# Graph, attention and gated recurrence on one core: fp16 value-and-rest node products in layers two and three, and a first layer woven into the building of the count matrix

### Which function is being tuned?

```python
xn = _layernorm(x)
# graph: three times
m = concatenate([h[dst], h[src] - h[dst]], -1) @ W + b
h = relu(segment_sum(m, dst) / maximum(cnt, 1))          # W: 512 x 256
graph = concatenate([xn, h1, h2, h3], -1) @ Wf + bf       # Wf: 1024 x 256
# attention
q = softmax(q, axis=-1) * SCALE;  k = softmax(k, axis=nodes)
a = einsum('de,nd->ne', einsum('nd,ne->de', k, v), q) @ Wout
mix = (a - mean(a)) * rsqrt(var(a) + eps) * gamma
x = x + graph + mix
# recurrence over the rows of layernorm(x), gates from U_*, V_*, b_*
c_new = h * c + i * g;  h_new = o * tanh(c_new);  x = x + h_new
```

### What does the change do?

The first layer's node products are no longer a stage of their own: each of the 20 tiles is placed before one of the 35 windows of counts, and its value and rest are taken in the same places of ScalarE's and VectorE's programs. The attention's normalization leaves VectorE: GpSimd subtracts the mean and multiplies by gamma, ScalarE scales, and TensorE adds the tile to the node product with an identity. The count products move to four other banks.

For the second and third layer ScalarE writes `h` scaled as fp16, VectorE writes its fp16 rest and splits the weights likewise, and the node products and the `Wd` products are three fp16 products (value x value, value x rest, rest x value) in place of one fp32 product. The node products of these layers and of the last stage go over four banks. The diff is cut to its core; declarations, semaphore names and the load order are left out.

```diff
-        gam = early(D)
+        gam = tmp[:, 1, 0:D]
...
-        att = kraw
+        att = yp32[:, 0:NT * D].rearrange("p (t n) -> p t n", t=NT)
...
+        h16 = hT[:, :, :].rearrange("p k n -> p (k n)").bitcast(FP16) \
+            .rearrange("p (k c q n) -> p k c q n", k=KH, q=2, n=CW)
+        Wcat16 = [Wcat[:, b, :, :].rearrange("p k n -> p (k n)").bitcast(FP16)
+                  .rearrange("p (k q n) -> p k q n", k=KH, q=2) for b in range(2)]
+        Wd16 = [Wd[:, b, :, :].rearrange("p k n -> p (k n)").bitcast(FP16)
+                .rearrange("p (k q n) -> p k q n", k=KH, q=2) for b in range(2)]
+        rounded = squares[:, :].bitcast(FP16)
...
+        def y_bank(l, t):
+            return ps[t % 2] if l == 0 else ps[(0, 1, 6, 7)[t % 4]]
...
+        def tiles_ahead(n):
+
+            return [t for t in range(NT) if n % SU == 0 and t * (NU // SU) // NT == n // SU]
...
+                pool.wait_ge(S["att_stats"], t + 1)
+                nc.gpsimd.tensor_scalar(att[:, t, :], att[:, t, :], stat[:, t, 0:1], None, ALU.subtract) \
+                    .then_inc(S["att_n"], 1)
+                pool.wait_ge(S["att_n"], 2 * t + 1)
+                nc.gpsimd.tensor_tensor(att[:, t, :], att[:, t, :], gam, ALU.mult).then_inc(S["att_n"], 1)
...
+            def first_part(l, t):
+                n = l * NT + t
+                act.wait_ge(S["y_done"], n + 1)
+                nc.scalar.activation(Yp[:, t, 0, :], y_bank(l, t)[:, 0:D], ACT.Identity, scale=y_scale[:, l:l + 1]) \
+                    .then_inc(S["y_hi"], 1)
+
+            def scale_attention(t):
+                act.wait_ge(S["att_n"], 2 * t + 2)
+                nc.scalar.activation(att[:, t, :], att[:, t, :], ACT.Identity, scale=rstd[:, t:t + 1]) \
+                    .then_inc(S["att_scaled"], 1)
+
+            act.wait_ge(S["scale_ready"], 1)
+            act.wait_ge(S["att_rstd"], 1)
+            scale_attention(0)
+            scale_attention(1)
+            for n in range(NU):
+                for t in tiles_ahead(n):
+                    first_part(0, t)
+                    if t + 2 < NT:
+                        scale_attention(t + 2)
+                act.wait_ge(S["counts_done"], n + 1)
+                nc.scalar.copy(AT[:, :, n * UG * G:(n + 1) * UG * G].rearrange("p s (g d) -> p s g d", d=G),
+                               ps[2 + n % 4][:, 0:UG * US].rearrange("p (g s d) -> p s g d", g=UG, s=NT)) \
+                    .then_inc(S["counts_stored"], 1)
...
+                        if l == LAYERS - 1:
+                            nc.scalar.activation(hT[:, k, c0:c0 + CW], tmp[:, k, :], ACT.Relu) \
+                                .then_inc(S["h_done"], 1)
+                            continue
+                        nc.scalar.activation(h16[:, k, c, 1, :], tmp[:, k, :], ACT.Relu,
+                                             scale=h_scale_f[:, l + 1, 0:1])
+                        nc.scalar.activation(tmp[:, k, :], tmp[:, k, :], ACT.Relu,
+                                             scale=h_scale_f[:, l + 1, 0:1]).then_inc(S["h_hi"], 1)
...
+            def split_weights(l):
+
+                dve.wait_ge(S["wf_loaded", l], 16)
+                for raw, parts in ((Wcat[:, l % 2], Wcat16[l % 2]), (Wd[:, l % 2], Wd16[l % 2])):
+                    n = raw.shape[2]
+                    vals = rounded[:, 0:KH * n].rearrange("p (k n) -> p k n", k=KH)
+                    step(nc.vector.tensor_copy(vals, raw))
+                    for k in range(KH):
+                        step(nc.vector.tensor_tensor(parts[:, k, 0, :], raw[:, k, :], vals[:, k, :], ALU.subtract))
+                    step(nc.vector.tensor_copy(parts[:, :, 1, :], vals))
+                nc.vector.nop().then_inc(S["w_split"], 1)
...
+                step(nc.vector.tensor_tensor(y_scale[:, l:l + 1], scale_f[:, l, 0:1], h_scale_f[:, l, 1:2], ALU.mult))
...
+                if l + 1 < LAYERS:
+                    power_below(bound[:, 0:1], h_scale[:, l + 1, :])
...
-                    nc.vector.scalar_tensor_tensor(out=Yp[:, t, 1, :], in0=ps[t % 2][:, 0:D],
-                                                   scalar=scale_f[:, l, 0:1], in1=Yp[:, t, 0, :],
+                    nc.vector.scalar_tensor_tensor(out=Yp[:, t, 1, :], in0=y_bank(l, t)[:, 0:D],
+                                                   scalar=y_scale[:, l:l + 1], in1=Yp[:, t, 0, :],
                                                    op0=ALU.mult, op1=ALU.subtract).then_inc(S["y_lo"], 1)
                 else:
                     dve.wait_ge(S["y_done"], n + 1)
-                dve.wait_ge(S["att_added"], t + 1 if l == 0 else NT)
                 if l > 0:
                     dve.wait_ge(S["cat_added"], n + 1 - NT)
-                nc.vector.tensor_tensor(X[:, t, :], X[:, t, :], ps[t % 2][:, D:2 * D], ALU.add) \
-                    .then_inc(S["cat_added"], 1)
+                if 0 < l < LAYERS:
+                    nc.vector.scalar_tensor_tensor(out=X[:, t, :], in0=y_bank(l, t)[:, D:2 * D],
+                                                   scalar=h_scale_f[:, l, 1:2], in1=X[:, t, :],
+                                                   op0=ALU.mult, op1=ALU.add).then_inc(S["cat_added"], 1)
+                else:
+                    nc.vector.tensor_tensor(X[:, t, :], X[:, t, :], y_bank(l, t)[:, D:2 * D], ALU.add) \
+                        .then_inc(S["cat_added"], 1)
                 if l == LAYERS:
 
                     dve.wait_ge(S["cat_added"], n + 1)
...
-            for t in range(NT + 1):
-                if t < NT:
-                    nc.vector.scalar_tensor_tensor(out=att[:, t, :], in0=att[:, t, :], scalar=stat[:, t, 0:1],
-                                                   in1=gam, op0=ALU.subtract, op1=ALU.mult) \
-                        .then_inc(S["att_n"], 1)
-                if t:
-                    dve.wait_ge(S["att_n"], t)
-                    nc.vector.scalar_tensor_tensor(out=X[:, t - 1, :], in0=att[:, t - 1, :],
-                                                   scalar=rstd[:, t - 1:t], in1=X[:, t - 1, :],
-                                                   op0=ALU.mult, op1=ALU.add).then_inc(S["att_added"], 1)
-                    second_part(0, t - 1)
-
+            def h_rests(l, c):
+
+                for k in range(KH):
+                    dve.wait_ge(S["h_hi"], (l * NC + c) * KH + k + 1)
+                    nc.vector.tensor_tensor(h16[:, k, c, 0, :], tmp[:, k, :], h16[:, k, c, 1, :], ALU.subtract) \
+                        .then_inc(S["h_done"], 1)
...
+                if n:
+                    for t in tiles_ahead((n - 1) * SU):
+                        second_part(0, t)
+            for t in tiles_ahead(NU - SU):
+                second_part(0, t)
...
+                        if l < LAYERS and t == 1:
+                            h_rests(l - 1, NC - 1)
...
+                        if l:
+                            nc.vector.scalar_tensor_tensor(out=tmp[:, k, 0:w], in0=ps[4 + k][:, 0:w],
+                                                           scalar=h_scale_f[:, l, 1:2], in1=tmp[:, k, 0:w],
+                                                           op0=ALU.mult, op1=ALU.add).then_inc(S["t2_done"], 1)
...
+                    if l + 1 < LAYERS and c + 1 < NC:
+                        h_rests(l, c)
...
+                    if l + 1 < LAYERS and c == 3:
+                        split_weights(l + 1)
...
-            def y_tiles(l):
+            def node_weights(l):
 
                 if l < LAYERS:
-                    pe.wait_ge(S["wcat_loaded", l], 16)
+                    pe.wait_ge(S["w_loaded", l], 32)
                 pe.wait_ge(S["wf_loaded", l], 16)
                 if l < LAYERS:
                     pe.wait_ge(S["scale_ready"], l + 1)
+                    if l:
+                        pe.wait_ge(S["w_split"], l)
+
+            def y_tile(l, t):
+
+                n = l * NT + t
+                if l and t * P % CW == 0:
+                    pe.wait_ge(S["h_done"], ((l - 1) * NC + t * P // CW + 1) * KH)
+                if l:
+                    pe.wait_ge(S["cat_added"], max(n - 3, NT))
+                elif t >= 2:
+                    pe.wait_ge(S["cat_added"], t - 1)
+                if l == 0:
+                    pe.wait_ge(S["att_scaled"], t + 1)
+                    for k in range(KH):
+                        nc.tensor.matmul(ps[t % 2][:, :], hT[:, k, col(t)], Wcat[:, 0, k, :],
+                                         start=(k == 0), stop=False, skip_group_check=True)
+                    ins = nc.tensor.matmul(ps[t % 2][:, D:2 * D], ident[:, :], att[:, t, :], start=False, stop=True,
+                                           skip_group_check=True)
+                elif l < LAYERS:
+                    c, j = divmod(t * P, CW)
+                    for k in range(KH):
+                        for h_part, w_part in ((1, 1), (1, 0), (0, 1)):
+                            ins = nc.tensor.matmul(y_bank(l, t)[:, :], h16[:, k, c, h_part, j:j + P],
```

(99 more changed lines are left out.)

### What does the profiler show before the change?

How to read it: one execution, slowest core, us unless ns; L and a number is a source line. 1 busy time by engine, 2 the same in 40 slices (tenths; PEclk the granted TensorE clock), 3 DMA queues, 4 the chain that set the end, 5 groups by cost and what they waited for, 6 DMA issues and landing times.

```text
span 1342.2 us, 38478 instructions
## 1 busy us (share of the span) xinstructions
PE 1147.3 (85%) x13655; PEld 771.3 (57%) x13655; DVE 822.4 (61%) x2667; ACT 419.9 (31%) x1687; POOL 25.5 (2%) x47
## 2 busy tenths in 40 slices
PE   4878886689999999999988888557988999799996
PEld 2446644554444444344455666446877888688884
DVE  5657789984433132412286777666777777777775
ACT  2214435730012001201035555443333333333331
POOL 1004000000000000000000000000000000000000
PEclk9988996569999999999988888655555555555555
DMA  7000000000000000000000000000000000000002
GB/s 203 1 1 0 1 0 17 1 1 0 1 8 9 0 8 1 0 0 9 8 24 1 0 0 0 1 1 1 0 1 3 0 0 0 2 2 0 0 0 78
DMA packets 14755, 12.97 MB, mean 10 GB/s; under 512 B 2168, under 2 KB 14428, under 8 KB 14684
## 3 DMA queue, kind: packets, MB, share of 16 engines
q1 hardware_dynamic: 14684, 11.99, 3.0%
HBM read 9.43 MB, written 2.56 MB: 9 GB/s over the span
## 4 chain that ended last, share of the span: by engine, by line
PE 48%; DVE 31%; ACT 13%; issue 7%; DVEq 1%; DMA 0%; ACTq 0%
PE bank L1387 19%; PE bank L1202 9%; DVE Yp L1114 8%; PE bank L1479 6%; DVE Yp L1124 6%; DVE rz L950 5%; ACT Yp L634 5%; ACT Yp L629 4%; PE bank L1407 4%; PE bank L1438 3%; ACT Yp L627 2%; PE bank L1456 1%; PE bank L1287 1%; DVE Yp L1129 1%; DVE AT L1083 1%
## 5 line engine op out<-in xcount | busy, mean ns | idle before, releaser
L1387 PE MATMUL bank<-AT,Yp 128*128 (+2 forms) x1200 | 258.2, 377 | 2.4 <-DVE Yp L910 2.4
L1479 PE MATMUL bank<-Yp,rz 128*128 128x32 f16 x3744 | 155.0, 187 | 92.4 <-DVE Yp L1129 50.2
L1456 PE MATMUL bank<-AT,ident_h 128*128 (+1 forms) x1878 | 203.2, 225 | 1.2 <-DVE AT L1083 1.2
L1479 PEld LDWEIGHTS bank<-Yp,rz 128*128 128x128 f16 x3744 | 123.6, 103 | 135.2 <-DVE Yp L1129 71.7
L1387 PEld LDWEIGHTS bank<-AT,Yp 128*128 (+1 forms) x1200 | 117.5, 98 | 144.4 <-issue 10.6
L1114 DVE TENSOR_TENSOR_SCAN Yp<-Yp 128x128 f32<-128x128 f32 x312 | 132.6, 425 | 93.9 <-ACT Yp L629 90.1
L1465 PE MATMUL bank<-Yp,rz 128*128 (+1 forms) x4800 | 175.7, 189 | 0.0
L1456 PEld LDWEIGHTS bank<-AT,ident_h 128*128 128x128 f16 x1878 | 150.7, 105 | 19.3 <-issue 1.4
L1465 PEld LDWEIGHTS bank<-Yp,rz 128*128 128x128 f16 x4800 | 156.7, 105 | 6.2
L627 ACT ACTIVATE Yp<-bank 128x64 f32<-128x64 f32 x312 | 70.7, 227 | 208.5 <-PE bank L1479 208.4
L1029 DVE SCALAR_TENSOR_TENSOR tmp<-bank,scale,rz 128x512 f32<-128x512 f32 (+1 forms) x30 | 20.9, 738 | 187.2 <-PE bank L1387 187.2
(11 more groups left out here) (201 smaller groups left out, 1195.1 us busy)
## 6 DMA issues: line engine op xcount, KB each, us to landing
out<-X SPq DMA_DIRECT2D x4, 512.0 KB
X<-in_x SPq DMA_DIRECT2D x3, 640.0 KB, 5.8
Wcat<-in_L_gnn_Wf SPq DMA_DIRECT2D x4, 256.0 KB, 4.1
AT<-in_L_mix_Wqkv SPq DMA_DIRECT2D x1, 768.0 KB, 8.6
Wcat<-in_L_gnn_W SPq DMA_DIRECT2D x3, 256.0 KB, 4.8
Wd<-in_L_gnn_W SPq DMA_DIRECT2D x3, 256.0 KB, 5.3
AT<-in_src SPq DMA_DIRECT2D x1, 640.0 KB
AT<-in_dst SPq DMA_DIRECT2D x1, 640.0 KB
```

What stands on the lines that cost most here:

```text
L1387: ins = nc.tensor.matmul(ps[base + k][:, 0:w], lhs, rhs, start=start and part == 0, stop=stop and part == 1)
L1456: nc.tensor.matmul(ps[2 * g + u % 2][:, 0:GW], ident_h[:, :], part, start=q == 0, stop=False, skip_group_check=True)
L1479: ins = nc.tensor.matmul(bank[:, o:o + CH], Vhi[:, k, col(b)], chunks(new_h[u % 2], 1, shift)[:, k], start=False, stop=k == KH - 1, skip_g ...
```

### What were the times without the change?

| | us or share |
|---|---|
| median of three runs | 1344.66 |
| the profiled execution | 1343.88 |
| its span | 1342.2 |
| TensorE busy | 1147.3 (85%) |
| VectorE busy | 822.4 (61%) |
| ScalarE busy | 419.9 (31%) |
| GpSimd busy | 25.5 (2%) |

### What did the forecast say?

The prediction took VectorE as the woven first stage's bound, TensorE as the layers'. First stage 17, node products 17 and Wd products 8 us sum to 42 us, so 1302 us, 8 in 10 between 1290 and 1324.

### Faster or slower?

Change in run time: -3.3%.

| | before | after |
|---|---|---|
| median, us | 1344.14 (4 runs) | 1299.26 (4 runs, 1296.84 to 1301.39) |
| ratio of the times | | 0.9668, 95% interval 0.9647 to 0.9689 |
| span of the profiled execution | 1342.2 | 1297.1 |
| TensorE busy, us | 1147.3 | 1109.1 |
| VectorE busy, us | 822.4 | 831.2 |

The account below looks back on a forecast made before the run.

Parts of the forecast that it names:

- The first stage: First layer's node products and counts, 176 to 283.7 us: about 90 us in place of 107, gain about 17 us.
- The step: First stage: two of four VectorE operations a tile, about 16 us, leave; 16 + 73 us stay, TensorE's 35 us hide under it.
- the 80% that had been forecast: Woven first stage: TensorE near 80% busy, with some 44 us at full clock plus counts of about 30, clock near 1.
- The strongest rival: First stage: weave drops TensorE to half clock, 138 us in place of 107, whole kernel 1351 us; chance of slower 0.03.
- The node products of layers two and three: Node stages of layers two and three: six fp16 products, 1.30 us a tile, 26 us for twenty; gain 8.4 us each.
- The price of 0.216 us: Layers two and three: one fp16 product of 512 columns costs 17.27/80 = 0.216 us, read from the profile before.
- the waiting for banks: Node stages of layers two and three: 1 to 1.5 us of waiting for the first banks, on top of 26 us.
- The `Wd` products: Layers two and three: from 3.43 to 2.6 us a chunk, ten chunks, gain 8 us.
- The added VectorE work: Layers two and three: rests of h and split of the weights fall in chunks where VectorE is mostly idle; no time given.
- The rest of the kernel: The recurrence and the last node stage: forecast to stay as they were.

### Why was the prediction right?

The prediction was 1302 us with a range of 1290 to 1324; the measured median is 1299.26 us.

**The main cause: TensorE's first node products now run under VectorE's one-hot rows, and in the later layers TensorE has fewer passes to make over enough banks.** In the profiled executions the first gives 19.7 us (the layers' sum starts at 268.5 in place of 288.2 us) and the second 25.8 us (13.0 and 12.8 us for the second and third layer). The first layer's own sum adds 0.5 and the rest of the kernel takes back 0.9. Both the mechanism and the sizes were forecast; the part that the extra banks play was not.

**The first stage was forecast at 17 us, by VectorE's sum; it gave 19.7.** The step was: two of four VectorE operations a tile leave, what stays is 16 + 73 us, and TensorE fits under it. VectorE was indeed busy without a break from 182 to 265 us, and TensorE was busy 56.0 of the 70 us from 190 to 260, the 80% that had been forecast. Runs that undo either half show that it takes both. With the attention's work moved off VectorE but the node products still a stage of their own, the kernel took 1333.19 us, 34 us more than with both, and its sum over the edges started 15 us later than in the kernel before: TensorE was full for 46 us, then VectorE for 73. With the weave but the attention's work on VectorE it took 1314.88 us, and its sum started only 1.4 us earlier than before: VectorE's own sum, 73 us of one-hot rows and 20 tiles of 1.6 us, was the length of the stage, 105.2 us. The 2.7 us over the forecast are mostly the size of one term: the rest and the sum of a tile were taken as half of VectorE's 32.5 us in the old stage, 0.8 us a tile and 16 us in all, but the halves are not equal. They take 0.40 and 0.33 us from start to start, 0.73 together, and the attention's two operations 0.92 (in the run that has them back). Only 19 of the 20 tiles come before the last build, so the term was 13.9 us. With 35 x 2.09 us of builds that is 87.0 us, where the forecast had about 90; a wait of 0.2 us and one build that took 0.5 longer bring it near the 87.9 from 176.99 to 264.89 us. From there to the first edge product it took 3.6 us in place of 4.5, with the 20 products that take the nodes' degrees at full clock (1.27 us in place of 2.28), and the stage began 0.9 us later. Tenths mean little here: in two other runs with the same woven first stage the sum started at 267.5 and 269.6 us, against 268.5.

**The strongest rival, that the weave would drop TensorE to half clock and make it the bound, did not happen.** The granted clock (full is 2.4 GHz, half 1.2) was 1.00 from 190 to 260 us. It did fall to 0.50 for about 3 us at the very start: TensorE had no work from about 174.7 to 177.7 us, since the first tile now waits for the attention's scale, and the products of its first tile took 3.42 us in place of 1.7. VectorE had two windows of one-hot rows to build meanwhile and waited 0.2 us, so the path lost next to nothing. The higher clock did not make VectorE faster: its pair of builds takes 2.09 us at 1.00 and at 0.50 alike. It was needed all the same. TensorE was busy for 71 us of the stage's 88; at half the clock that would be about 140 us (an estimate, from 3.42 against 1.72 us for a tile), more than VectorE's 88, and no run here shows a weave at half clock. The nearest is the weave with the attention's work on VectorE, where the granted clock was 0.84 from 230 to 260 us and VectorE still was the bound.

**The node products of layers two and three were forecast at 8.4 us each; the stage went from 35.7 to 26.9 us, 8.8 us, in the second layer, and gave 8.7 in the third.** The price of 0.216 us for an fp16 product of 512 columns, read from the edge products, held for the new ones: 96 of them in 21.00 us are 0.219. The Trainium skill's page "TensorE: Matmul & The Clock Gate", section "Wait — 56ns, not 53.3ns?", gives 215.7 ns from start to start at 512 columns at the full clock; the trace agrees with 17.27/80 = 0.216 us. By the Trainium skill's page "FP8 and Floating Point Precision", section "TensorE Precision Notes", a true fp32 product is four passes; the `Wd` products agree, 3.43 us for four products of 512 columns, 0.86 us each, which is 3.97 times 0.216.

**The banks were the part that the prediction did not price.** It gave the waiting for banks 1 to 1.5 us (with four banks it was 0.9: 26.9 us for 20 tiles of 1.30) and took the gain from the passes alone. With fp32 products and four banks the kernel took 1322.69 us and the second layer's node stage 34.4 us; with fp16 products and two banks 1308.83 us and 32.4 us; with both 26.9 us. In that layer the banks alone bring 1.3 us and the fp16 products alone 3.3 us, together 8.8. (In the third layer the stage with two banks took 33.8 us, but two of its tiles ran at a granted clock of 0.64.) The reason is the bank's round: product, value, rest and sum take about 2.98 us with fp16 products, 1.49 us a tile over two banks, where TensorE needs 1.30. With fp32 products TensorE needs 1.72 us a tile, and the same round works out at some 3.4 us, 1.70 us a tile (an estimate: 1.72 in place of 1.30 in the round above), which just keeps up: before the change the stage ran at 1.74 us a tile. So the second pair of banks had little to give before the product was shortened. The forecast came out right although it did not price them, because the change had them: with fp16 products alone, 5.5 us of the second layer's 8.8 would have been missing.

**The `Wd` products were forecast at 8 us and gave 8.3:** 3.43 to 2.59 us in each of eight chunks, and 3.18 to 2.40 in the narrower last chunk of either layer. The added VectorE work (rests of `h`, split of the weights) lengthened no chunk: the edge products of a chunk still take 17.27 us and follow each other without a wait in the chain.

**The rest of the kernel was forecast unchanged** and took 674.2 us behind the third layer in place of 673.3. In the profiles of the four other runs it took 671.0 to 673.5, so this 0.9 us is no effect of the change that these runs could show.

### What carries over to other kernels?

When two stages behind each other are bound by different engines, the time of weaving them came out here as the larger of the two engines' sums (87.9 us, in which VectorE waited for 0.2, and 105.2 us with more work on VectorE), so it pays to weave and to lighten the engine with the larger sum together; either one alone gave less than it did in company, or even cost time. Read the bound from the sums of both engines in both stages before placing anything. When a product is made shorter, work out anew how long a bank is held until its last reader is done: with two banks, half of that round is the floor of a tile.

### What did the hardware show beyond that?

VectorE's second one-hot build (128 x 2304, fp16, two inputs in SBUF) took 1.87 us where the others take 1.35, in the one place where GpSimd was still working, on its last multiplication of the attention (177.73 to 178.54 us). In the timeline of the changed kernel, start, length, engine, line, operation:

```profile
176.72 0.92 POOL L477 TENSOR_SCALAR Yp<-Yp,stat 128x256 f32<-128x256 f32 x1
176.99 0.97 DVE L1010 TENSOR_TENSOR rz<-iota_u,pair_u 128x1440 f16<-128x1440 f16 x1
...
177.73 0.81 POOL L480 TENSOR_TENSOR Yp<-Yp,tmp 128x256 f32<-128x256 f32 x1
177.88 1.87 DVE L1010 TENSOR_TENSOR rz<-iota_a,pair_a 128x2304 f16<-128x2304 f16 x1
...
180.50 1.35 DVE L1010 TENSOR_TENSOR rz<-iota_a,pair_a 128x2304 f16<-128x2304 f16 x1
```

It is not chance: the two other runs that have the same work in the same place show 1.88 us for this build, and the run with the weave but without GpSimd's work shows 1.35. GpSimd's multiplication took 0.81 us there and 0.72 in the run where VectorE had nothing to do beside it. The Trainium skill's page "SBUF — State Buffer", section "SBUF: two separate sides", names an exclusive lock on a pair of ports between GpSimd and a VectorE operation with two SBUF inputs; the 0.5 us fit it, though the lock itself is not shown here. The build before it fits it less well: it began inside GpSimd's subtraction (176.72 to 177.64 us) and took 0.97 us, only 0.07 more than the others of its size, where waiting for the end of the subtraction would have cost some 0.65.

In the stage before, GpSimd was busy 6.4 of 10 us beside VectorE, and VectorE's multiplication with two SBUF inputs took 406 ns in the median against 407 in the kernel before. That says nothing on the ports, because the two never met: from 141.22 to 142.05 us GpSimd waited, as in every tile, and the multiplication ran from 141.45 to 141.86. So what it costs VectorE when such operations do overlap is seen here only in the one build, 0.5 us.
